# One-hot operands of a gather by matmul laid out contiguously, built in pairs, in a two-layer transformer kernel whose engine orders are rewritten

## The diff under test

The operands are laid out with the token first, so that the elements of one token are contiguous, in `high_hot` (128), `low_hot` (32) and `scaled` (32 in each of three parts). To build them with an innermost run of two elements, the turned digits and the factors are stored twice, side by side (`TWICE = 2`). `onehot` becomes one instruction of 2048 elements in place of two of 1024, and `scale` becomes three of 512 elements in place of one of 1536; ACT and three of the five instructions of `zs` write double the elements. The two constants that held numbers repeated 8 times are stored once (`iotah` 128 x 128, `iotal` 128 x 32). The tables of orders are written anew for PE, ACT, DVE and SP; they hold the same steps as before, and the number of PSUM banks and buffers stays. `POOL_PLAN` is as it was.

```diff
-RUN = 8
-RUNS = CHUNK // RUN
+TWICE = 2
...
-    sc0:0.0/2 sc0:0.1/4 spread:0.6/5 sc0:0.2/1 pv0:0.0 sc0:0.3/3 spread:0.7/0 sc0:0.4/2 pv0:0.1 mix:0.0 sc0:0.5/4 mix:0.1
...
+    spread:0.1/4 max0:0.28/0 max0:0.29/3 max0:0.30/4 max0:0.31/5 spread:0.2/2 spread:0.3/1 nm0:0.0/0 sc0:0.0/2 spread:0.4/1
...
-        iotah = sb("iotah", [P, HI, RUN], BF16)
-        iotal = sb("iotal", [P, SPAN, RUN], BF16)
+        iotah = sb("iotah", [P, HI], BF16)
+        iotal = sb("iotal", [P, SPAN], BF16)
...
-        turnedh = sb("turnedh", [P, P], BF16)
-        turnedl = sb("turnedl", [P, P], BF16)
+        turnedh = sb("turnedh", [P, P, TWICE], BF16)
+        turnedl = sb("turnedl", [P, P, TWICE], BF16)
...
-        low_hot = sb("low_hot", [P, SPAN, P], BF16)
-        high_hot = sb("high_hot", [P, ONE_HOTS, RUNS, HI, RUN], BF16)
-        scaled = sb("scaled", [P, SCALED, PARTS, SPAN, CHUNK], BF16)
+        low_hot = sb("low_hot", [P, P, SPAN], BF16)
+        high_hot = sb("high_hot", [P, ONE_HOTS, CHUNK, HI], BF16)
+        scaled = sb("scaled", [P, SCALED, PARTS, CHUNK, SPAN], BF16)
...
-        factors = sb("factors", [P, PARTS, P], BF16)
+        factors = sb("factors", [P, PARTS, P, TWICE], BF16)
...
-                        ins = mm(ps[:, k * SPAN:(k + 1) * SPAN], high_hot[:, use % ONE_HOTS, k // RUN, :, k % RUN], scaled[:, use % SCALED, a, :, k],
+                        ins = mm(ps[:, k * SPAN:(k + 1) * SPAN], high_hot[:, use % ONE_HOTS, k, :], scaled[:, use % SCALED, a, k, :],
                                  start=(a == 0), stop=(a == PARTS - 1))
...
-                fn(turnedh[:, :], ps[:, 0:P], ACT.Copy)
-                fn(turnedl[:, :], ps[:, P:2 * P], ACT.Copy)
+                fn(full(turnedh), ps[:, 0:P].unsqueeze(2).broadcast_to([P, P, TWICE]), ACT.Copy)
+                fn(full(turnedl), ps[:, P:2 * P].unsqueeze(2).broadcast_to([P, P, TWICE]), ACT.Copy)
...
-                v.tensor_tensor(full(picks), ps[:, :].rearrange("p (t l) -> p t l", l=SPAN), low_hot[:, :, at].rearrange("p l t -> p t l"), ALU.mult).then_inc(drained["pick"], 1)
+                v.tensor_tensor(full(picks), ps[:, :].rearrange("p (t l) -> p t l", l=SPAN), low_hot[:, at, :], ALU.mult).then_inc(drained["pick"], 1)
...
-                for k in range(RUNS):
-                    at = slice(CHUNK * n + RUN * k, CHUNK * n + RUN * (k + 1))
-                    ins = v.tensor_tensor(high_hot[:, use % ONE_HOTS, k, :, :], turnedh[:, at].unsqueeze(1).broadcast_to([P, HI, RUN]),
-                                          full(iotah), ALU.is_equal)
+                shape = [P, CHUNK, HI // TWICE, TWICE]
+                ins = v.tensor_tensor(high_hot[:, use % ONE_HOTS, :, :].rearrange("p t (h r) -> p t h r", r=TWICE),
+                                      turnedh[:, CHUNK * n:CHUNK * (n + 1), :].unsqueeze(2).broadcast_to(shape),
+                                      iotah[:, :].rearrange("p (h r) -> p h r", r=TWICE).unsqueeze(1).broadcast_to(shape), ALU.is_equal)
                 ins.then_inc(high_hot_ready, 1)
...
-                shape = [P, PARTS, SPAN, CHUNK]
-                v.tensor_tensor(scaled[:, use % SCALED, :, :, :], low_hot[:, :, at].unsqueeze(1).broadcast_to(shape),
-                                factors[:, :, at].unsqueeze(2).broadcast_to(shape), ALU.mult).then_inc(scaled_ready, 1)
+                shape = [P, CHUNK, SPAN // TWICE, TWICE]
+                for a in range(PARTS):
+                    ins = v.tensor_tensor(scaled[:, use % SCALED, a, :, :].rearrange("p t (l r) -> p t l r", r=TWICE),
+                                          low_hot[:, at, :].rearrange("p t (l r) -> p t l r", r=TWICE),
+                                          factors[:, a, at, :].unsqueeze(2).broadcast_to(shape), ALU.mult)
+                ins.then_inc(scaled_ready, 1)
```

More of the change, by code:

```diff
@@ L136 @@
+    pv1:3.3 sc1:3.5/12 pv1:3.4 proj1:3.0/4 pv1:3.5 ctx1:3.1/5 flip1:3.1/3 proj1:3.1/0
 """
@@ L165 @@
[L165 to L169 removed]
+    firsts:0.1 norm0:1.0 firsts:0.2 texp:0.0 init:0.2 up:1.0 up:1.1 seconds:0.1 firsts:0.3 seconds:0.2 seconds:0.3 firsts:0.4
@@ L188 @@
-    max0:1.31 onehot:1.7 nm0:1.0 max1:0.10 topv:2.1 max1:0.11 topi:2.1 nm1:0.0 lift1:0.0 out1:0.0 topl:2.0 topp:2.1 topl:2.1
-    left:2.0 places:2.0 left:2.1 topw:2.1 lift1:0.1 left:2.2 left:2.3 match:2.0 lowhot:2.0 left:2.4 onehot:2.0 left:2.5
-    onehot:2.1 match:2.1 left:2.6 left:2.7 over0:1.0 over0:1.1 split0:2.0 res0:1.0 res0:1.1 norm1:1.0 hs:3.0 pick:2.0 over1:0.0
-    hs:3.1 pick:2.1 max0:2.0 pick:2.2 max0:2.1 max0:2.2 match:2.2 max0:2.3 pick:2.3 max0:2.4 weigh:2.0 zs:2.0 pick:2.4 max0:2.5
@@ L197 @@
-    max1:1.5 left:3.6 left:3.7 max1:1.6 max1:1.7 max1:1.8 max1:1.9 max1:1.10 max1:1.11 nm1:1.0 lift1:1.1 topv:3.0 topi:3.0
-    fin1:0.0 topp:3.0 round1:1.0 topl:3.0 topw:3.0 topv:3.1 topi:3.1 topp:3.1 over0:2.0 topl:3.1 split0:3.0 places:3.0 out1:1.0
-    over0:2.1 topw:3.1 over1:1.0 lowhot:3.0 onehot:3.0 res0:2.0 onehot:3.1 res0:2.1 over1:1.1 norm1:2.0 max0:3.0 fin1:1.0
-    match:3.0 max0:3.1 round1:2.0 match:3.1 max0:3.2 pick:3.0 max0:3.3 max0:3.4 max0:3.5 max0:3.6 max0:3.7 pick:3.1 max0:3.8
@@ L205 @@
[L205 to L208 removed]
+    left:0.2 topv:0.1 left:0.3 topi:0.1 left:0.4 topp:0.1 left:0.5 topw:0.1 left:0.6 max0:0.0 topl:0.1 left:0.7 max0:0.1
@@ new lines @@
+    max0:1.26 topw:2.0 max0:1.27 scale:1.5 max0:1.28 scale:1.6 max0:1.29 max1:0.9 max0:1.30 onehot:1.5 max0:1.31 max1:0.10
+    nm0:1.0 max1:0.11 scale:1.7 nm1:0.0 onehot:1.6 topv:2.1 onehot:1.7 topi:2.1 lift1:0.0 out1:0.0 lift1:0.1 topl:2.0 topp:2.1
+    topl:2.1 topw:2.1 places:2.0 left:2.0 left:2.1 lowhot:2.0 left:2.2 onehot:2.0 left:2.3 match:2.0 onehot:2.1 left:2.4
+    match:2.1 left:2.5 left:2.6 left:2.7 over0:1.0 over0:1.1 split0:2.0 over1:0.0 res0:1.0 res0:1.1 norm1:1.0 pick:2.0 hs:3.0
@@ new lines @@
+    max0:2.22 scale:2.7 max1:1.0 max0:2.23 max1:1.1 max0:2.24 max0:2.25 max1:1.2 max0:2.26 max1:1.3 max0:2.27 lift1:1.0
+    max0:2.28 max0:2.29 max0:2.30 left:3.0 max0:2.31 left:3.1 nm0:2.0 max1:1.4 max1:1.5 left:3.2 left:3.3 max1:1.6 max1:1.7
+    left:3.4 max1:1.8 max1:1.9 left:3.5 max1:1.10 max1:1.11 nm1:1.0 left:3.6 lift1:1.1 left:3.7 topv:3.0 topi:3.0 topp:3.0
+    fin1:0.0 topl:3.0 round1:1.0 over1:1.0 topw:3.0 over1:1.1 topv:3.1 out1:1.0 topi:3.1 topp:3.1 fin1:1.0 topl:3.1 topw:3.1
+    places:3.0 lowhot:3.0 onehot:3.0 onehot:3.1 match:3.0 over0:2.0 over0:2.1 split0:3.0 match:3.1 res0:2.0 res0:2.1 norm1:2.0
```

250 lines of the change are left out of this document (123 added, 127 removed).

## What the kernel has to compute

```python
# layer 0, feed-forward, for one batch; h is (256 tokens, 128)
h = act(einsum('btd,cd->btc', hidden, W_up) + b_up)
h = einsum('btc,pc->btp', h, W_down) + b_down
sim = einsum('pbthn,hkpn->pbthk', q, keys)          # q = h @ W_q.T; 45 keys, 8 heads, two halves
scores, idx = top_k(sim, 8)
...                                                  # 8x8 sums, top 8 again: sc, indices (0..2047)
de, ue = down_embed[indices], up_embed[indices]
z = einsum('btd,bthkd->bthk', h, de)
z = act(z * softmax(sc))
out = einsum('bthk,bthkd->btd', z, ue)
...
x = x + s * silu(out)                                # then layer 1: attention, int8 linear as gate
```

## Where the time went without the edit

| | |
|---|---|
| median of 3 runs | 748.70 us (748.28 to 749.79) |
| the profiled execution's own time | 744.73 us |
| its span, first to last instruction | 742.9 us |
| PE busy | 632.8 us (85% of the span) |
| DVE busy | 510.4 us (69%) |
| ACT busy | 248.7 us (33%) |
| mean granted clock of TensorE | 0.846 of 2.4 GHz |

### Profiler output for the unedited kernel

How to read it: one execution, slowest core, us unless ns; L and a number is a source line. 1 busy time by engine, 2 the same in 40 slices (tenths; PEclk the granted TensorE clock), 3 DMA queues, 4 the chain that set the end, 5 groups by cost and what they waited for, 6 DMA issues and landing times.

```text
span 742.9 us, 13998 instructions
## 1 busy us (share of the span) xinstructions
PE 632.8 (85%) x5494; PEld 428.4 (58%) x5511; DVE 510.4 (69%) x1469; ACT 248.7 (33%) x518; POOL 54.3 (7%) x43
## 2 busy tenths in 40 slices
PE   5925568999978799998968999899957799999897
PEld 4713457674466588752546988642436679813462
DVE  2798999795579988975269842549979985200572
ACT  3642101317741111167523112466511101164433
POOL 5032000002300000023000001210000000000000
PEclk9976965799997855699989659999988655999999
DMA  7432330002052300030062200000173300000000
GB/s 250 136 115 82 109 150 6 18 1 115 2 143 93 114 2 2 4 116 1 27 151 72 102 2 1 3 1 15 36 200 126 118 2 2 3 1 0 1 15 15
DMA packets 15156, 43.64 MB, mean 59 GB/s; under 512 B 3376, under 2 KB 10800, under 8 KB 11987
## 3 DMA queue, kind: packets, MB, share of 16 engines
q1 hardware_dynamic: 14694, 42.55, 17.5%
q10 hardware_dynamic: 396, 0.20, 0.1%
HBM read 39.40 MB, written 3.15 MB: 57 GB/s over the span
## 4 chain that ended last, share of the span: by engine, by line
PE 55%; DVE 25%; DMA 9%; issue 6%; ACT 3%; SPq 2%; ACTq 0%; DVEq 0%
PE turn L721 14%; PE experts L731 8%; PE outs L895 6%; DMA stackk<-scratchk 6%; DVE nmax L1387 4%; PE turn L829 4%; PE turn L809 3%; PE turn L860 3%; DVE picks L1333 2%; PE turn L697 2%; PE turn L662 2%; PE turn L876 2%; DMA scratchk<-parts 2%; DVE z L1335 2%; DVE shared L1316 1%
## 5 line engine op out<-in xcount | busy, mean ns | idle before, releaser
L1153 ACT ACTIVATE probs<-turn 128x512 f32<-128x512 f32 x176 | 99.5, 597 | 75.2 <-PE turn L860 34.4
L1387 DVE TENSOR_REDUCE nmax<-turn 128x2 f32<-128x512 f32 x128 | 87.1, 688 | 35.9 <-PE turn L809 34.8
L721 PEld LDWEIGHTS turn<-scaled,high_hot 128*128 128x128 bf16 x1536 | 103.7, 150 | 12.0 <-issue 7.3
L721 PE MATMUL turn<-scaled,high_hot 128*128 128x32 bf16 x1536 | 104.9, 247 | 6.5 <-issue 3.2
L809 PE MATMUL turn<-stackk,stackq 125*128 125x256 bf16 x256 | 61.1, 346 | 36.0 <-DMA stackk<-scratchk 27.2
L895 PE MATMUL outs<-probs,v 128*32 128x512 f32 x256 | 69.0, 618 | 7.3 <-ACT probs L1153 5.4
L613 POOL TENSOR_TENSOR dots<-left,dots 128x512 bf16<-128x512 f32 x32 | 43.5, 1367 | 428.3 <-ACT dots L1041 428.3
L731 PE MATMUL experts<-shared,dots 128*128 128x256 f32 x256 | 60.1, 395 | 0.5 <-ACT dots L1046 0.4
L710 PE MATMUL turn<-dots,shared 128*128 128x32 bf16 x1536 | 44.8, 181 | 17.9 <-DVE shared L1316 11.6
L1046 ACT ACTIVATE dots<-turn 128x512 f32<-128x512 f32 x32 | 19.2, 599 | 116.0 <-PE turn L721 116.0
L710 PEld LDWEIGHTS turn<-dots,shared 128*128 128x128 bf16 x1536 | 44.0, 100 | 23.0 <-DVE shared L1316 13.5
(11 more groups left out here) (179 smaller groups left out, 944.2 us busy)
## 6 DMA issues: line engine op xcount, KB each, us to landing
shared<-scratchh SPq DMA_DIRECT2D x16, 1024.0 KB, 5.7
shared<-w_up_table SPq DMA_DIRECT2D x4, 2048.0 KB, 8.3
stackq<-scratchq SPq DMA_DIRECT2D x12, 384.0 KB
scratchq<-parts SPq DMA_DIRECT2D x4, 384.0 KB, 2.6
stackk<-scratchk SPq DMA_DIRECT2D x12, 96.0 KB
xnext<-x SPq DMA_DIRECT2D x4, 256.0 KB, 2.7
wup<-w_wup SPq DMA_DIRECT2D x1, 1024.0 KB, 5.6
xres<-x SPq DMA_DIRECT2D x4, 256.0 KB, 9.6
```

Of the source, the lines that this page charges most:

```text
L721: ins = mm(ps[:, k * SPAN:(k + 1) * SPAN], high_hot[:, use % ONE_HOTS, k // RUN, :, k % RUN], scaled[:, use % SCALED, a, :, k], start=(a = ...
L1153: fn(probs[:, at % PROBS, :], ps[:, :], ACT.Exp).then_inc(exp_done[layer], 1)
L1387: v.tensor_reduce(nmax[:, :, m], ps[:, :].rearrange("p (t k) -> p t k", k=S), AX.X, ALU.max, negate=True)\
```

## Measured

Faster: a run takes 6.1% less time than it did.

The changed kernel takes 704.4 us, the median of its runs (698.5 to 711.0), where the kernel before took 748.5 us beside it. The ratio is 0.939, with a 95% interval of 0.932 to 0.946: 44 us, 6%, faster. A second set of runs gave 702.6 us and a ratio of 0.942 (0.937 to 0.946). The profiled execution took 698.5 us over a span of 696.7.

The account below looks back on a forecast made before the run. PE (85% busy) was taken to bind with DVE (69%), strided `spread` leading the chain at 14%. Five stretches, 137.9 + 148 + 156 + 160 + 94.6 = 696.5 us of span, gave 702 us timed; range 682 to 730.

Parts of the forecast that it names:

- The price of `spread`: `spread` matmuls on PE: contiguous operands give them `pick`'s price, 104.9 to 44.8 us, 60.1 us less PE time.
- DVE's prices: DVE per chunk: `pick` product 0.35 us less, `onehot` 0.05 less, `scale` 0.13 more; with `zs` 7.4 us less in all.
- this rival: `onehot` and `scale` on DVE: pairs run one element at a time, DVE 61 us longer, 763 us timed; 6 in 100.
- Stretch 1: Span up to DVE's split of batch 0's maxima (`nm0`): 132.7 to 137.9 us, top-k parts +8.4, `onehot` -1.2, prices -2.
- Stretch 2: From batch 0's `nm0` to batch 1's: 148 us, between PE's 146.4 and DVE's 157.5, near PE's end.
- Stretches 3 and 4: From batch 1's `nm0` to batch 3's: 156 and 160 us, cheaper `spread` less work moved in, each less 3 for clock.
- Stretch 5: From batch 3's `nm0` to the end: 14.2 us of PE work moves out, 94.6 us with the old 10.4 idle.
- SP's moves: SP's reordered loads of batch 3's tokens and stacks: cost nothing; if cover were gone, PE waits 11 us for stacks.
- the order keeps DVE's gaps: Rival for all stretches: PE's gain only becomes waiting for DVE, 721 us of span, 727 timed; 17 in 100.
- the layout isn't what slowed the matmuls: Rival for `spread`: a chunk stays at 3.28 us, 747 us timed, no change; 3 in 100.
- The rival of the clock: Stretches 1 to 4: contiguous chunks keep clock 1.00, PE's other work gains 50 us, half on path, 677 timed; 10 in 100.

Follow-up runs that it names:

- the kernel with both steps: The changed kernel, but `spread` reads weights with step 8 and moving elements with step 16, as the kernel before did; 754.2 us, ratio to before 1.010.

## Looking back

### Why the prediction was right, point by point

**The price of `spread`** was right, 60.1 us predicted and 59.9 measured, and so was its reason, the access by PE: the kernel with both steps brings back 3.28 us per chunk on the new tiles. That `spread` and `pick` had the same shape and differed in the layout alone was the row to build on.

**DVE's prices** were right. DVE in order of time, each with its successor, against the earlier trace rows:

```profile
109.28 1.08 DVE L1365 TENSOR_TENSOR scaled<-low_hot,factors 128x512 bf16<-128x512 bf16 x3
110.28 0.68 DVE L1389 TENSOR_REDUCE nmax<-turn 128x2 f32<-128x512 f32 x1
...
118.39 1.21 DVE L1354 TENSOR_TENSOR high_hot<-turnedh,iotah 128x2048 bf16<-128x2048 bf16 x1
119.52 0.68 DVE L1389 TENSOR_REDUCE nmax<-turn 128x2 f32<-128x512 f32 x1
```

From start to start `scale` takes 1.00 us (1.0 predicted) and `onehot` 1.13 (1.15); the product in `pick` takes 0.68 (0.69 expected). In sum DVE lost 6.0 us, not 7.4. That pairs would go at the packed rate was a judgement, with 6 in 100 against it. That this rival's time, 763 us, came out at 762 when the pairs were taken away is in part luck. Its 61 us count from the kernel before and were put on a span in which DVE was already 7.4 us cheaper, so its own terms make 771; and in the experiment `low_hot`, 9 us of the rival, kept its pairs.

**Stretch 1** was mis-sized: 137.9 predicted, 133.2 measured. The order's share was right, +7.2 against +6.2 (133.2 less 127.0 of the old order). The layout's share was not, -2 against -5.7 (127.0 less 132.7). Half of the -5.7 is DVE's busy time, 107.5 to 104.6 us. The other half is DVE's idle time, 25.2 to 22.4 us, which I had held constant. None of it was a wait for `spread`: those, 8.9 us in all, lie in stretches 2 to 4. DVE's waits for ACT's `hs` fell from 13.8 to 12.2 us and those for the maxima's matmuls from 1.1 to none; why, isn't shown.

**Stretch 2** went the other way, 151.4 for 148. PE's busy time was 126.3 (129 predicted), but its idle time grew from 17.4 to 25.1 us, not to the 19 that I had put. DVE came to 123.8 us busy (121.7). I had named the wait for DVE here as the place where the gain stops, and chose too near PE's end of the two.

**Stretches 3 and 4** were within 1 us, the third by its terms and the fourth by luck. In stretch 3 PE was busy 142.5 us (146.5 less 3 for the clock predicted) and idle 12.7 (12.3). In stretch 4 it was busy 142.6 us, 4.0 more than the 141.6 less 3 that I had put, and idle 18.4, 3.0 less than the 21.4. The mean clock rose from 0.88 and 0.79 to 0.95 and 0.90.

**Stretch 5** was right by two mis-sized terms, 95.9 for 94.6. PE's busy time fell by 22.0 us, not 14.2: the cut goes through a `mix`, so that 12.6 us of `mix` had stood behind it, not one `mix` of 7.5. The rest is work that I saw leave and did not price: masks of `sc1`, the last `max1`, `nm1` and `ctx1`. And PE's idle time rose from 10.4 to 19.5 us, where I had kept it. The longest of PE's waits in this stretch, after (us in total, times, longest us):

```profile
PE turn L635 <- DVE qf L1216: 5.2, 1, 5.2
```

The wait for `qf` was shorter before, when the work that moved out still covered it:

```profile
PE turn L636 <- DVE qf L1217: 0.8, 1, 0.8
```

**SP's moves** were costed at nothing. PE's wait for the stacks fell from 27.2 to 17.1 us in all, and with the old order and the new layout it is 26.4, so the new orders gained it; whether SP's table or the other three did isn't shown. The new wait of 10.4 us ahead of batch 0's attention is as long as what that saved.

**The rivals.** That the order keeps DVE's gaps (727 us) fell with the result, and even with the old order it is 708 us. That the layout isn't what slowed the matmuls fell with the chunks at 1.35 us. The rival of the clock came true in part: strided chunks did bring the clock down, as the last section shows, but the time stayed near the forecast. I had put it at half of 50 us. The nearest measure is the 19.9 us that PE's other matmuls took longer with both steps; between the two kernels of this change they took 519.6 us in place of 527.9, 8.3 less.

### What to carry to other kernels

When two matmul stages have the same shape and one costs more, compare the steps of their operands: a step of 16 bytes in the weights, or of 32 in the moving operand, made a chunk 2.3 times as dear and brought the clock down for the work around it; one of 4 bytes cost nothing. Where DVE has to write the contiguous layout, give each repeated input a run of two, since an innermost step of zero cost 58 us here. And an order belongs to its prices: the same order lost 16 us with the old matmuls and gained about 5, no more than the runs scatter, with the new ones, and a wait that was moved off one queue turned up in another place three times.
